# Issuing the maxima of the last attention six events ahead of the batches in place of eight

**Profiler page.** How to read it: one execution, slowest core, us unless ns; L and a number is a source line. 1 busy time by engine, 2 the same in 40 slices (tenths; PEclk the granted TensorE clock), 3 DMA queues, 4 the chain that set the end, 5 groups by cost and what they waited for, 6 DMA issues and landing times.

```text
span 447.4 us, 11398 instructions; the slowest of 8 cores (441.9 to 447.4 us)
## 1 busy us (share of the span) xinstructions
PE 400.2 (89%) x4597; PEld 195.9 (44%) x4597; DVE 337.8 (75%) x808; ACT 310.2 (69%) x418; POOL 123.9 (28%) x171
## 2 busy tenths in 40 slices
PE   4897988779899999999999989787999999999985
PEld 4673333354334444444444435642344444444432
DVE  4666786549898999889898801397999999999801
ACT  1673464653557888887888897632578888888894
POOL 4127363742222544555544340000000000000000
PEclk8898598999999999999999999997899999999999
DMA  7769999953106475948011117996043754500000
GB/s 191 282 154 176 198 254 215 239 128 96 56 24 94 80 132 98 152 114 133 27 50 37 37 37 110 129 129 94 1 74 41 111 90 59 77 1 1 3 1 7
DMA packets 16892, 44.03 MB, mean 98 GB/s; under 512 B 3860, under 2 KB 10136, under 8 KB 15048
## 3 DMA queue, kind: packets, MB, share of 16 engines
q1 hardware_dynamic: 15432, 38.39, 44.9%
q0 software_dynamic: 1408, 4.92, 4.2%
HBM read 32.61 MB, written 10.69 MB: 97 GB/s over the span
## 4 chain that ended last, share of the span: by engine, by line
PE 52%; DVE 27%; ACT 6%; issue 3%; POOL 2%; DVEq 0%; ACTq 0%; POOLq 0%
DVE max_part L943 22%; PE ps L1298 18%; PE ps L1254 12%; PE ps L1271 9%; PE ps L1125 5%; ACT probs L724 4%; PE ps L1110 1%; PE ps L1151 1%; PE ps L1163 1%; DVE stats L847 1%; PE ps L1305 1%; POOL rstd L552 1%; PE ps L1221 1%; POOL xh L567 0%; PE ps L1135 0%
## 5 line engine op out<-in xcount | busy, mean ns | idle before, releaser
L943 DVE TENSOR_REDUCE max_part<-ps 128x1 f32<-128x512 f32 (+2 forms) x422 | 271.6, 695 | 32.0 <-PE ps L1254 30.3
L724 ACT ACTIVATE probs<-ps 128x1024 f32<-128x1024 f32 (+1 forms) x224 | 223.5, 1009 | 56.2 <-PE ps L1271 51.6
L1298 PE MATMUL ps<-probs,cross_values 128*17 128x256 f32 x816 | 65.1, 385 | 3.6 <-ACT probs L724 3.0
L1298 PE MATMUL ps<-probs,last_values 128*17 128x256 f32 x816 | 65.8, 389 | 2.4 <-ACT probs L724 1.7
L1271 PE MATMUL ps<-cross_queries,keys 51*128 51x128 bf16 x816 | 59.0, 218 | 0.5 <-ACT cross_queries L736 0.5
L1271 PE MATMUL ps<-last_queries,keys 51*128 51x128 bf16 x816 | 53.8, 220 | 0.6 <-ACT last_queries L736 0.6
L1254 PE MATMUL ps<-keys,cross_queries 51*128 51x512 bf16 (+1 forms) x156 | 50.8, 374 | 3.5 <-DVE max_part L943 1.3
L1254 PE MATMUL ps<-keys,last_queries 51*128 51x512 bf16 (+1 forms) x156 | 51.0, 376 | 0.0
L552 POOL TENSOR_TENSOR rstd<-mv,minus_half 128x4 f32<-128x4 f32 (+2 forms) x19 | 17.4, 917 | 93.6 <-DVE mv L860 93.6
L1271 PEld LDWEIGHTS ps<-cross_queries,keys 51*128 51x128 bf16 x816 | 37.9, 94 | 9.9 <-issue 6.9
L1271 PEld LDWEIGHTS ps<-last_queries,keys 51*128 51x128 bf16 x816 | 36.3, 95 | 13.3 <-issue 9.0
(11 more groups left out here) (147 smaller groups left out, 439.3 us busy)
## 6 DMA issues: line engine op xcount, KB each, us to landing
keys<-last_k_parts SPq DMA_DIRECT2D x48, 200.1 KB, 8.8
keys<-cross_k_parts SPq DMA_DIRECT2D x24, 200.1 KB, 7.1
cross_k_parts<-kp POOLq DMA_DIRECT2D x12, 384.0 KB, 9.9
last_k_parts<-kp SPq DMA_DIRECT2D x12, 384.0 KB, 2.9
nat<-in_ctx SPq DMA_DIRECT2D x12, 256.0 KB, 4.3
keys<-cross_k_parts SPq DMA_DIRECT2D x24, 128.0 KB, 9.3
keys<-cross_k_parts SPq DMA_DIRECT2D x24, 72.1 KB, 2.4
keys<-own_k_parts SPq DMA_DIRECT2D x48, 32.0 KB, 5.6
```

The lines of the kernel that those rows point to most:

```text
L724: nc.scalar.activation(probs[:, g % 2, :, 0:n, :].rearrange("p s t q -> p s (t q)"), src, ACT.Exp, scale=SCALE).then_inc(sem(f"{at.name}_e ...
L943: nc.vector.tensor_reduce(max_part[:, p % 2, half, k:k + 1], src.rearrange("p b n -> p (b n)"), AX_X, ALU.max).then_inc(sem(f"{at.name}_ma ...
L1298: last = nc.tensor.matmul(ps[32 * n:32 * n + VW, O_BANK, 0:2 * P], values[at.name][:, t, p, :], probs[:, g % 2, :, n, :], start=(t < TILES ...
```

**Old kernel.**

| | before |
|---|---|
| time, median of 3 runs | 449.61 us |
| the profiled execution's own time | 449.76 us |
| its span, slowest core | 447.4 us |
| spans of the 8 cores | 441.9 to 447.4 us |
| busy PE / DVE / ACT / POOL | 400.2 / 337.8 / 310.2 / 123.9 us |
| DVE `L943` (partial maxima) x422 | 271.6 us, mean 695 ns |
| ACT `L724` (exponentials) x224 | 223.5 us, mean 1009 ns |
| last attention's batches | about 310 to 441 us |

**Reference program.**

```python
xq  = _ada_ln(x_q, t_vec, Wss_q, bss_q)
xkv = _ada_ln(x_kv, t_vec, Wss_kv, bss_kv)
q = (xq @ Wq + bq).reshape(B, Lq, nh, dh)
kv = (xkv @ Wkv + bkv).reshape(B, Lkv, 2, nh, dh)
scores = jnp.einsum('bqhd,bkhd->bhqk', q, kv[:, :, 0]) / jnp.sqrt(jnp.float32(dh))
attn = jax.nn.softmax(scores, axis=-1)
out = jnp.einsum('bhqk,bkhd->bqhd', attn, kv[:, :, 1]).reshape(B, Lq, H)
return x_q + (out @ Wp + bp)
```

**Change tried.** The number of events ahead, 8 for both long attentions, becomes 6 for the last one; the cross attention keeps 8.

```diff
-OWN_AHEAD, AHEAD = 5, 8
+OWN_AHEAD, AHEAD, LAST_AHEAD = 5, 8, 6
...
-                        Attention(2, "last", CTX, AHEAD, True, THREE, 4))
+                        Attention(2, "last", CTX, LAST_AHEAD, True, THREE, 4))
```

**Outcome.** Change in run time: +1.1%.

The kernel with the change took 453.76 us (median of 14 runs) beside 448.22 us for the kernel before: a ratio of 1.0107, 95% interval 1.0079 to 1.0136, so 3.5 to 6.1 us slower. In some executions the cores of one die run at a lower granted clock and take longer; the ratios, the mean spans and the medians of the experiments leave these out, so a ratio is not the quotient of the two medians above. The profiled execution took 453.97 us, its slowest core's span 451.5 us.

The account below looks back on a forecast made before the run. The prediction took VectorE's maxima to bound the last attention until its ScalarE-bound tail. Tail -1.0, six boundaries +2.1 and the seventh +0.4 us gave +1.5 us on 449.6, so 451.1 us, range 448.3 to 453.8.

Parts of the forecast that it names:

- VectorE sets the pace of the last attention: Last attention, 380 to 400 us: VectorE busy 19.61 of 20 us, mostly with 169 maxima of 658 ns; ScalarE has idle time.
- the turn would fall directly before its own scores, and TensorE would wait there with the next maximum behind: Pair boundaries: in-order TensorE waits for turn and ScalarE's copy before issuing scores and next maximum; 1.65 us from the turn.
- six boundaries would cost 0.35 us each, 2.1 us together: Six pair boundaries: 1.65 us to the next maximum against 1.3 us of queued maxima, so VectorE idles 0.35 us more each.
- the tail would shrink by 1.0 us, less 0.4 us for the last turn: After the last maximum: 0.96 of a batch less, about -1.0 us; seventh boundary, in that tail, about +0.4 us idle ScalarE.

**Why the prediction was right in direction and short in size.**

The kernel became 4.8 us slower (1.07%, interval 0.79 to 1.36%). The main cause is where the turn of a pair's maxima falls: directly before the scores that read it. With eight events ahead as before, but the turn moved to that place, and with the last key load moved so that no instruction fetch was in its way, the kernel took 452.79 us, 1.04% more than before (0.72 to 1.36%). With six ahead, the turn put back one batch earlier and the same load moved, it was 0.21% (-0.14 to 0.55%) from the kernel before. So it is the place and, within what the time can show, not the number. Neither repair gives the time back alone: with the turn put back and the load in its old place it was 0.97% slower, with the load moved and the turn late 1.04%. The mean span of the eight cores tells the two apart: with six ahead the turn's place is worth 2.7 us of it with the load in its old place (448.43 against 445.75) and 3.3 us with the load moved (3.98 less 0.66, each against the kernel before on its chip).

- **That VectorE sets the pace of the last attention:** right. Its maxima kept 658 ns each, and its idle time before them went from 1.7 to 9.2 us, 2.5 us of it in the one stretch where TensorE ran out of instructions.
- **That the turn would fall directly before its own scores, and TensorE would wait there with the next maximum behind:** right. The scores' weight load waits 1.01 us for ScalarE's copy at such a boundary.
- **That six boundaries would cost 0.35 us each, 2.1 us together:** the step that failed, by its size. The forecast took 1.65 us from the turn to the next maximum and 1.32 us of maxima queued. The trace has 1.77 us (376.51 to 378.28) and 0.99 us queued (to 377.50), so VectorE idles 0.78 us, 0.59 more than before, and the pair takes 0.64 us more. It also idles 0.18 us once more one maximum later. Over the attention its waits for TensorE, 325 to 440 us, are 5.8 us where no fetch is held up, beside 1.1 us before: +4.7 us in place of +2.1.
- **That the tail would shrink by 1.0 us, less 0.4 us for the last turn:** the 1.0 us was there. With six ahead and the turn early, the time from the last maximum to the end of the attention's sums fell from 20.96 to 19.87 us. With the turn late it fell to 20.58 only, so the last turn cost 0.7 us. And the gain bought nothing: with six ahead VectorE reached the end of the second pair's maxima 0.75 us later after the first copy (17.33 against 16.58 us), and small waits of 0.2 to 0.3 us came up in its later stretches. The smaller lead by itself is a loss of 0.5 to 0.9 us. The prediction had no such term: it left out that the same two events are missing at the start.
- **What no term of it foresaw:** in the fifth of the seven stretches from turn to turn TensorE ran out of instructions, on all eight cores of the profiled run and by 0.5 to 2.3 us. The stretch took 17.84 to 19.60 us; with the last pair's keys loaded four batches later, and nothing else changed, it took 16.90 or 16.91 on all eight. That is 1.4 us on the mean core, and the mean span fell by 1.05 us, with a standard error of 0.6. On the time itself this was not separated from the changed kernel's (ratios 1.0104 and 1.0107).
- **The chances:** 0.87 stood on a change within 1% and 0.10 on slower by more. The measured 1.07% lies just over that line, and its interval holds both sides of it. The time of 453.76 us is at the upper end of the range of 448.3 to 453.8, as 1.5 us were forecast and 4.8 measured. That it lies inside is luck: the kernel before came out at 448.22 us over 14 runs and not at the 449.61 us that the forecast started from, and 4.8 us on 449.61 would have been 454.4.

By the sum, 4.5 us of the change's own plus 1.4 us of the held-up fetch make 5.9 us on a core, and 4.8 us were measured, within 3.5 to 6.1: the metric is the slowest of eight cores, whose first copy of this attention falls between 302.28 and 307.06 us in the changed kernel's profiled run, and a stall on a core that is ahead costs nothing.

How much of the measured 4.8 us is the fetch is open: it can be large. With six ahead and the turn early the kernel was 0.97% slower (0.55 to 1.39%) with the load in its old place, and 0.21% (-0.14 to 0.55%) with it moved: the two intervals touch at 0.55%. On the mean span, each against the kernel before on its chip, the fetch is worth 1.7 us there (2.35 less 0.66).

Fetches start late rather than fail. With the last load moved, the fetch of core 6 began 3.4 us after the fifth turn's copy (377.8 and 374.3 us), ahead of the burst; in the changed kernel, with TensorE's order the same, it began 10.3 us after it (387.3 and 377.0), at the burst's end. In the four profiled kernels with a stall, the 25 cores whose fetch was held up are those whose fifth stretch grew, and on the other 7 it went through, 3.8 to 4.5 us into the burst. From one fetch to the next took 14.6 to 17.3 us on the 25, and at most 14.6 us on every core without the stall. When a fetch is asked for isn't in the trace; that it was held up is read from these distances. In the kernel before, the first three bursts of key loads also held a fetch back to their ends (on core 6, fetches at 339.5, 355.6 and 372.8 us, bursts ending at 340.2, 356.1 and 373.2), and TensorE had enough instructions left there. In the fourth the fetch went through on all eight cores, 2.3 to 2.8 us after the burst's first packet. The Trainium skill, "Runtime: NRT & Kernel Launch", section "Instruction fetch mechanics", says that instructions are refilled in blocks of 16 KiB, 256 instructions, each fetched while the one before is worked through, at a cost that is mostly hidden. The block size agrees with the 16 KB packets here, and this trace shows a case where the cost isn't hidden, 2.8 us before one weight load. Why a fetch sometimes gets through a burst and mostly doesn't was not settled. The Trainium skill, "DMA: Bandwidth & Descriptors", section "Queues, rings and completion order", has each DMA engine alternate between its queues packet by packet; the fetches that waited until the whole burst was through don't look like that, and the measurement decides.

**What to carry to other kernels.**

A lead counted in events also decides, by rounding, in which iteration a rare event falls: print the order and look for an event that now stands directly before its reader on an engine that works in order. Put the lead and the place of such an event into separate constants, so that one can be tuned without the other. When a change shifts a stream by under a microsecond, compare the stretch times of all cores: one stretch that grows alone, with "issue" as its reason, can point at an instruction fetch behind a burst of loads, and moving the burst tests it without touching the engine.

**What the runs showed of the hardware.**

- A burst of six loads of 200 KB lasts 8 to 10.5 us, and a 16 KB instruction fetch that falls due in it mostly starts at its end, within 1 us. Steady batches fetch such a block about every 8 to 10 us. Where one fetch started 17.3 us after the one before, TensorE ran dry; over the cores of the changed kernel for 0.5 to 2.3 us. With the load moved the longest such distance was 14.6 us, and there was no stall.
- It is not settled by the program alone: with the same instructions it happened on five cores of eight in one run (six ahead, turn early), for 1.7 to 1.9 us of the stretch on four and 3.6 us on the one whose clock fell, and on seven of eight in another (eight ahead, turn late).
- A pause of that kind can cost more than itself: after a stall of 1.7 us the granted clock was 0.65 over the next 2 us, and the stretch grew by 3.6 us. After two more of 1.7 us, in the kernel with the maximum moved ahead of the scores, it was 0.50 from 392 or 394 us to 396, and the stretches grew by 5.0 us. The longest stall, 2.3 us on core 6 of the changed kernel, left it at 1.00.
